# Neighbour sums as products with a dense adjacency matrix in a four-layer graph network on one Trainium2 core

## The chip, the cores and the metric

The kernel runs on one core of one Trainium2 chip. The metric is the device time of one execution, in microseconds (us), lower is better. The kernel before was executed three times: 7453.2, 7444.28 and 7437.42 us, median 7444.28.

The engines are named as in the profile: PE is the matrix engine (PEld its loads of the stationary operand), DVE is VectorE, ACT is ScalarE, POOL is GpSimd, SP is SyncE, which here only issues transfers. DMAs issued by SP go through the hardware queue (q1), those issued by POOL through the software queue (q0).

## What is computed

Four graph layers over one graph of 3125 nodes and 53125 edges (both directions of 25000 random pairs, and one self edge per node), sorted by destination. Every node has 256 features. Everything is f32.

```python
x = _layernorm(x + typed_attention(x, ..., node_type_4, edge_type_8, src, dst))
x = _layernorm(x + _L1(x, ..., src, dst))       # convolution, then top-2 of 64 experts, then a batch norm
x = _layernorm(x + _L2(x, edge_index, ...))     # linear layer on x + neighbour sum, then a batch norm
x = _layernorm(x + _L3(x, edge_index, edge_type_3, edge_attr_32, ...))  # three relational passes

# the neighbour sum of _L1
h = feats * jax.lax.rsqrt(deg_out)[:, None]
m = jax.ops.segment_sum(h[src], dst, num_segments=n) * jax.lax.rsqrt(deg_in)[:, None]
x = m @ W_gc + b_gc + (feats @ W_res + b_res)

# the neighbour sum of _L2
agg = jax.ops.segment_sum(x[src], dst, num_segments=N)
h = jnp.einsum('nf,hf->nh', x + agg, W) + b

# the edge part of _L3, the same in all three passes
ew = edge_attr @ edge_w + edge_b
```

Both neighbour sums are products of one and the same 3125 x 3125 matrix, which counts the edges from a source to a destination, with a 3125 x 256 matrix of features.

## The kernel before, in words

The nodes stand in 25 tiles of P = 125 rows, the edges in 425 tiles of 125. A "slot" is one edge tile seen from one window of nodes: an edge tile whose destinations lie in two windows takes two slots. `slot_tables` (L194) makes the tables of slots once, in two turns: for windows of 125 nodes (450 slots), and of 50 nodes (490 slots, used in the relational passes). A turn finds the edge tile of each slot on DVE, makes one-hot columns `pick` from it (L284), and PE picks from each edge table with five products per table (L365).

The program is a chain of blocks. Each block gives every engine its own list of instructions, semaphores order them within the block, and a block ends with a barrier over all engines. So one block's time adds to the next one's, and within a block the slowest engine or queue counts. The order is: `constants`, `slot_tables`, `project` (L370), `attention_scores`, `segment_softmax`, `weighted_messages`, `attention_output`, `row_norm` "norm0", `graph_sum` "sum1", `conv_and_router` (L1142), `route`, `experts`, `combine`, `batch_norm`, "norm1", `graph_sum` "sum2", `linear` (L1607), `batch_norm`, "norm2", `split_edge_product` (L1676), and three times `relation_pass` (L1777) and `relation_mix`.

The parts that the change touches:

- `row_norm` (L1018) normalizes 25 tiles on DVE (L1049). For norm0 it also multiplies each tile by 1/sqrt(out degree) into `scaled` (L1053). SP writes the 25 tiles to a table in DRAM in five transfers (L1067).
- `graph_sum` (L1091), twice, 450 slots each: ACT copies row numbers (L587), POOL issues one indirect transfer for each slot, which gathers the 125 source rows of 1 KB (L577), DVE makes a 125 x 125 one-hot from the destinations (L611), PE multiplies one-hot and rows (L1119, f32, for which the trace shows two instructions to a product), and DVE adds the result to the tile's place in `acc` (L829). A ring of 10 buffers stands between them.
- `conv_and_router` scales each tile of `acc` by 1/sqrt(in degree) (L1177), puts it beside the node's own features, transposes four 128-column pieces on PE (L1227), copies them out on ACT (L1204) and multiplies with both weights into one bank (L1236).
- `linear` adds `acc` and the nodes on DVE (L1633), transposes (L1655), copies out (L1643), and multiplies with two 128-row pieces of the weights (L1663).
- `split_edge_product` writes the edge attributes as the sum of three bf16 numbers, in six parts, to a table `attr_parts` that the relational passes read. It works in 10 steps of 85 x 2000 numbers. Per step: SP loads 0.66 MB (L1706), ACT makes the upper part, a copy of it and the middle part (L1740, L1742, L1745), DVE does the two subtractions and a copy (L1765, L1772, L1774), another copy is POOL's in even and DVE's in odd steps (L1751, L1768), and SP stores 1.99 MB (L1719). A ring of 3 buffers.

Of the kernel before, what the change touches and what calls it, by code (L numbers as in the profile page):

```python
# [28 lines left out]
P = 125  # L29
# [14 lines left out]
PACK = 64  # L44
JC, JP = 5, EDGE_TILES // 5
# [148 lines left out]
def slot_tables(nc, c):  # L194
# [6 lines left out]
    with ExitStack() as ctx:  # L201
        def sb(name, shape, dt=F32):
# [5 lines left out]
        border_i, border = sb("border_i", [JP, WINS], I32), sb("border", [JP, WINS])  # L208
        past = sb("past", [JP, JC, WINS])
        key = sb("key", [WINS, 1])  # L210
        slot_i, slot = sb("slot_i", [128, WSLOTS], I32), sb("slot", [128, WSLOTS])
        passed = sb("passed", [WINS, WSLOTS])
        tile = sb("tile", [128, WSLOTS])
        edge_tile = sb("edge_tile", [128, WSLOTS])
        row_i = sb("row_i", [128, JC], I32)
        row_f = sb("row_f", [128, JC])
        pick = sb("pick", [JP, JC, WSLOTS])
        dst_s, val = sb("dst_s", [P, WSLOTS]), sb("val_s", [P, WSLOTS])
# [3 lines left out]
                 (WIN, WINS, WSLOTS, ["dst", "src", "t3"])]  # L222
# [4 lines left out]
        with nc.Block() as block:  # L227
# [19 lines left out]
            @block.gpsimd  # L247
            def _(pool):
                pool.iota(slot_i[:, :], [[1, WSLOTS]], base=0, channel_multiplier=0).then_inc(pool_done, 1)
                pool.iota(row_i[:, :], [[JP, JC]], base=0, channel_multiplier=1).then_inc(pool_done, 1)  # L250
                pool.iota(border_i[:, :], [[1, WINS]], base=0, channel_multiplier=0).then_inc(pool_done, 1)

            @block.vector
            def _(v):
# [10 lines left out]
                for n in ("before", "after"):  # L265
                    do(v.tensor_tensor(flt[n][:, :, :], flt["dst"][:, :, :], flt[n][:, :, :], ALU.is_equal))
                    do(v.tensor_scalar(flt[n][:, :, :], flt[n][:, :, :], -1.0, 1.0, ALU.mult, ALU.add))
                n_picked = 0
                for turn, (width, tiles, slots, tables) in enumerate(kinds):
# [11 lines left out]
                    do(v.tensor_scalar(tile[:, 0:slots], c.ps[7][:, 0:slots], -1.0, None, ALU.add))  # L281
# [6 lines left out]
                    if turn == 0:  # L288
                        do(v.tensor_copy(c.tile_row[0:1, :, 0:RING], by_round))
                    if turn == 1:  # L290
# [38 lines left out]
                    else:  # L329

                        do(v.tensor_copy(dst_s[:, :], taken("dst")))
                        do(v.scalar_tensor_tensor(out=dst_s[:, :], in0=t_of, scalar=-float(WIN), in1=dst_s[:, :],
                                                  op0=ALU.mult, op1=ALU.add))
                        do(v.tensor_scalar(val[:, :], dst_s[:, :], float(WIN - 1), None, ALU.is_le))
# [1338 lines left out]
PARTS = 3  # L1673


def split_edge_product(nc, c):  # L1676

# [520 lines left out]
```

## Time and profile before

| | us |
|---|---|
| median of three executions | 7444.28 |
| the profiled execution, its time | 7465.3 |
| its span | 7463.5 |
| POOL busy in the span | 3961.6 (53%) |
| DVE busy | 3902.2 (52%) |
| PE busy | 5158.5 (69%) |
| mean granted TensorE clock | 0.733 of full speed |

Times in the rows are us from the start of the span. A row of groups reads: line, engine, operation, output tile and input tiles, shapes, count; then busy us and mean ns of one; then the idle time of the engine just before these instructions, and what ended it. A row of windows reads: the stretch and its length, then for PE, PEld, DVE, ACT and POOL the busy us with the number of instructions, then the granted clock as a share of 2.4 GHz, the mean busy share of the 16 DMA engines, and GB/s.

### The profile page before, as it was taken

The numbers are of one execution on the slowest core, as the hardware profiler recorded it, in microseconds if no ns is written. First come the engines' busy times: TensorE is split into PE (matmuls) and PEld (weight loads), VectorE is DVE, ScalarE is ACT, GpSimd is POOL, SyncE is SP. The second block draws the span as 40 slices with busy tenths as digits, with TensorE's granted clock in tenths as the row PEclk, the third lists the DMA queues.
The fourth block names the chain that finished last, engine by engine and source line by source line (L and its number), as shares of the span: only waits on it lengthen the run. The fifth ranks groups of instructions, "written<-read, shape, count | busy, mean of one in ns | idle before, by whom it ended". The sixth has DMA issues, their size and how long they took to land. (4 is left out here: it accounts for less than half of the span.)

```text
span 7463.5 us, 126777 instructions
## 1 busy us (share of the span) xinstructions
PE 5158.5 (69%) x22926; PEld 3649.4 (49%) x22927; DVE 3902.2 (52%) x9808; ACT 1383.6 (19%) x4189; POOL 3961.6 (53%) x3193
## 2 busy tenths in 40 slices
PE   6996777367775777559935777307778777777775
PEld 4994444133352333448822333206666666666665
DVE  4334666566654443422215444426766676666765
ACT  0111222011100000212200000122332233223331
POOL 0004878388826777020034777007884688648880
PEclk9996666555575555779965555658989889888888
DMA  2333333333313333068832333134453455435451
GB/s 55 117 117 94 85 85 85 93 82 82 83 32 82 85 85 81 4 196 261 263 97 67 85 85 85 53 129 117 118 118 90 107 118 119 102 96 119 119 117 57
DMA packets 817530, 757.98 MB, mean 102 GB/s; under 512 B 501195, under 2 KB 689325, under 8 KB 816903
## 3 DMA queue, kind: packets, MB, share of 16 engines
q0 software_dynamic: 406400, 410.10, 22.6%
q1 hardware_dynamic: 407900, 343.64, 15.7%
q10 hardware_dynamic: 3130, 3.20, 0.1%
q8 instruction: 28, 0.46, 0.0%
q14 instruction: 72, 0.58, 0.0%
HBM read 647.16 MB, written 105.85 MB: 101 GB/s over the span
## 5 line engine op out<-in xcount | busy, mean ns | idle before, releaser
L1812 POOL DMA_INDIRECT rel_got<-x_table,tile_src x1275 | 1602.5, 1257 | 712.5 <-issue 248.7
L1874 PE MATMUL banks<-rel_hot,rel_msg 125*128 125x150 f32 x5880 | 1206.4, 334 | 304.4 <-ACT rel_msg L1846 302.2
L577 POOL DMA_INDIRECT sum_got<-x_table,sum_rows x900 | 1093.6, 1215 | 524.0 <-ACT sum_rows L587 294.0
L1119 PE MATMUL banks<-sum_got,sum_hot 125*125 125x256 f32 x1800 | 1075.3, 701 | 410.3 <-DMA sum_got<-x_table,sum_rows 245.6
L1874 PEld LDWEIGHTS banks<-rel_hot,rel_msg 125*128 125x128 f32 x5880 | 967.6, 220 | 399.0 <-DVE acc L1902 283.4
L829 DVE TENSOR_TENSOR acc<-acc,banks 125x256 f32 (+1 forms) x1350 | 570.2, 422 | 905.9 <-PE banks L1119 723.5
L577 POOL DMA_INDIRECT keys<-key_table,rows_a x450 | 548.4, 1219 | 764.8 <-issue 736.2
L1119 PEld LDWEIGHTS banks<-sum_got,sum_hot 125*125 125x125 f32 x1800 | 445.4, 309 | 1039.6 <-issue 742.7
L1846 ACT ACTIVATE rel_msg<-rel_prod 125x256 f32<-125x256 f32 x1470 | 612.8, 417 | 1406.7 <-DVE rel_prod L1915 1383.2
L1859 PE MATMUL banks<-ew_parts,rel_attr 99*125 99x256 bf16 x1470 | 468.2, 319 | 566.3 <-DMA rel_attr<-attr_parts 563.3
L1902 DVE TENSOR_TENSOR acc<-acc,banks 128x300 f32 x1470 | 685.4, 466 | 242.9 <-PE banks L1874 229.4
L1915 DVE TENSOR_TENSOR rel_prod<-rel_got,banks 125x256 f32<-125x256 f32 x1470 | 610.9, 416 | 375.8 <-PE banks L1861 189.4
L577 POOL DMA_INDIRECT got_b<-msg_table,rows_b x450 | 566.9, 1260 | 237.4 <-ACT rows_b L587 131.3
L879 PE MATMUL banks<-msg_b,hot_b 125*125 125x264 f32 x900 | 487.5, 665 | 224.6 <-DVE msg_b L903 204.1
L664 PE MATMUL banks<-nodes_b,hot_t 125*125 x900 | 459.0, 625 | 200.9 <-DVE prod L689 179.8
L1859 PEld LDWEIGHTS banks<-ew_parts,rel_attr 99*125 99x125 bf16 x1470 | 226.8, 154 | 649.1 <-issue 384.0
L879 PEld LDWEIGHTS banks<-msg_b,hot_b 125*125 125x125 f32 x900 | 220.3, 293 | 491.3 <-DVE msg_b L903 234.2
L1861 PE MATMUL banks<-ew_parts,rel_attr 96*125 96x256 bf16 x1470 | 447.9, 305 | 0.0
L1527 POOL DMA_INDIRECT chosen<-expert_table,pos x50 | 61.9, 1239 | 600.2 <-ACTq L1522 585.3
L664 PEld LDWEIGHTS banks<-nodes_b,hot_t 125*125 125x125 f32 x900 | 205.6, 284 | 352.6 <-issue 352.5
L587 ACT COPY sum_rows<-src_idx 125x2 int32 (+1 forms) x450 | 85.8, 192 | 1327.6 <-DMA sum_got<-x_table,sum_rows 1259.7
L689 DVE TENSOR_TENSOR prod<-keys,banks 125x256 f32<-125x256 f32 x450 | 189.6, 421 | 246.6 <-DMA keys<-key_table,rows_a 218.1
(329 smaller groups left out, 6830.1 us busy)
## 6 DMA issues: line engine op xcount, KB each, us to landing
w<-in_w SPq DMA_DIRECT2D x226, 512.0 KB
rel_attr<-attr_parts SPq DMA_DIRECT2D x1470, 46.9 KB
key_table<-stage SPq DMA_DIRECT2D x25, 1000.0 KB
msg_table<-stage SPq DMA_DIRECT2D x25, 1000.0 KB
rel_got<-x_table,tile_src POOLq DMA_INDIRECT x1275
attr_parts<-attr_split SPq DMA_DIRECT2D x10, 1992.2 KB
sum_got<-x_table,sum_rows POOLq DMA_INDIRECT x900, 4.2
xr<-row_table SPq DMA_DIRECT2D x113, 125.0 KB
```

The lines of the kernel that those rows point to most:

```text
L577: pool.indirect_dma_start(ring[:, r, :], None, table, bass.IndirectOffsetOnAxis(rows[:, r:r + 1], 0)).then_inc(filled[r], 16)
L664: pe.matmul(c.ps[2 + r % BUFS][0:P, 0:D], hot_t[:, r % 2, :], c.nodes_b[:, ds(t, 1), :].rearrange("p a d -> p (a d)"), start=True, stop=Tr ...
L829: v.tensor_tensor(to, to, part, ALU.add).then_inc(added, 1)
L879: pe.matmul(c.ps[r % BUFS][0:P, 0:W], hot[:, r, :], msg[:, r % BUFS, :], start=True, stop=True).then_inc(summed, 1)
L1119: pe.matmul(c.ps[r % BUFS][0:P, 0:D], hot[:, r, :], got[:, r, :], start=True, stop=True).then_inc(summed, 1)
L1812: pool.indirect_dma_start(got[:, t % TRING, :], None, table, bass.IndirectOffsetOnAxis(c.tile_src[:, t:t + 1], 0))\
L1846: a.activation(msg[:, r % BUFS, :], prod[:, r % BUFS, :], ACT.Relu).then_inc(msg_ready, 1)
L1859: pe.matmul(c.ps[n % EW][0:P, 0:D], attr[:, n % RING, 0, :], c.ew_parts[:, 0, :], start=True, stop=False)
L1861: pe.matmul(c.ps[n % EW][0:P, 0:D], attr[0:K, n % RING, 1, :], c.ew_parts[0:K, 1, :], start=False, stop=True).then_inc(scaled, 1)
L1874: mm = pe.matmul(c.ps[6 + r % 2][:, k * COLS:(k + 1) * COLS], msg[:, r % BUFS, k * 128:(k + 1) * 128], hot[:, r, :], start=True, stop=True)
L1902: v.tensor_tensor(to, to, c.ps[6 + n % 2][:, 0:KC * COLS].rearrange("p (g n) -> p g n", n=WIN), ALU.add).then_inc(added, 1)
L1915: v.tensor_tensor(prod[:, r % BUFS, :], flat(got[:, ds(k, 1), :]), c.ps[r % EW][0:P, 0:D], ALU.mult).then_inc(prod_done, 1)
```

## The change

1. `slot_tables` gets a third turn, for windows of 25 nodes: DWINS = 125 windows, DSLOTS = 550 slots. It makes three tables: `dense_low` (a source's number within its tile of 125), `dense_key` (25 x source tile + destination within the window, 0 to 624) and the window of each slot. 13 more DVE instructions on 85 x 625 numbers take each source apart into tile and rest.
2. A new block `adjacency_and_split` follows, before `project`. For each slot DVE makes two one-hots in bf16 from an int16 iota: `hot_low` (125 edges x 126) and `hot_cell` (125 x 650). PE multiplies them in two halves of 325 columns, adding up the slots of a window in two PSUM banks (four pairs of banks in turn). ACT copies each finished window (125 x 650 f32) to `adj_stage` and zeroes its banks; SP stores it to `c.adj` in DRAM (2600 bytes for each of 125 rows; 125 windows, 40.6 MB). All products are exact counts.
3. The attribute split moves into that block: all five copies and casts of a step are POOL's, with the step's loads and stores, which so go through the software queue. DVE keeps the two subtractions, and does them after each group of 50 slots. The ring has 2 buffers in place of 3. `split_edge_product` is gone.
4. `dense_sum` takes the place of `graph_sum` twice. SP reads the adjacency in 14 transfers (12 of 125 x 20 x 325 f32, 2 of 125 x 5 x 325; 1300 bytes a row; a ring of 3). PE multiplies 128 feature columns of a node tile (stationary) with 500 adjacency columns (moving: 20 pieces of 25 columns, 1300 bytes apart): 300 products of 500 columns and 50 of 125, f32. Its result is the transposed sum, 128 x 2 x 3125, which ACT copies out.
5. norm0 scales the nodes in place for that product, and norm0 and norm1 write no table. `conv_and_router` takes its columns of the transposed sum without a transpose (two transposes a tile in place of four), puts the two products into two halves of a bank, and scales by 1/sqrt(in degree) behind the product. `linear` multiplies sum and nodes one after the other (four products a tile in place of two).
6. One more `clear_semaphores`, a barrier over all engines, after the new block.

```diff
+def dense_sum(nc, c, name, x, acc):
+    WIDE, B = 20, 3
+    chunks = [(w, min(WIDE, DWINS - w)) for w in range(0, DWINS, WIDE)]
+    units = [(k, half) for k in range(len(chunks)) for half in range(2)]
...
+                for u, (k, half) in enumerate(units):
+                    w, n = chunks[k]
+                    if u >= B:
+                        sp.wait_ge(used, u - B + 1)
+                    sp.dma_start(adj[:, u % B, 0:n, :], c.adj[w:w + n, :, half * DHALF:(half + 1) * DHALF]
+                                 .rearrange("w p n -> p w n")).then_inc(loaded[u % B], 16)
...
+                    for h in range(first, last):
+                        at = (h - first) * DWIN
+                        for o in range(KC):
+                            mm = pe.matmul(c.ps[k % 2 * KC + o][:, 0:n * DWIN], x[:, h, o * 128:(o + 1) * 128],
+                                           adj[:, u % B, 0:n, at:at + DWIN], start=(h == 0), stop=(h == NODE_TILES - 1))
+                    mm.then_inc(used, 1)
...
+                for k, (w, n) in enumerate(chunks):
+                    a.wait_ge(used, 2 * k + 2)
+                    for o in range(KC):
+                        a.copy(acc[:, o, w * DWIN:(w + n) * DWIN], c.ps[k % 2 * KC + o][:, 0:n * DWIN]).then_inc(kept, 1)
...
+def adjacency_and_split(nc, c):
+    B, S = 2, 4
...
+                for n in range(len(steps) + 2):
+                    if n >= 2:
+                        keep(n - 2)
+                    if 1 <= n <= len(steps):
+                        lower(n - 1)
+                    if n < len(steps):
+                        upper(n)
...
+                for win in range(DWINS):
+                    sp.wait_ge(taken, win + 1)
+                    sp.dma_start(c.adj[win], stage[:, win % S, :]).then_inc(kept[win % S], 16)
...
+                    act.wait_ge(placed, stop)
+                    if win >= S:
+                        act.wait_ge(kept[b], 16 * (win // S))
+                    act.copy(stage[:, b, :].rearrange("p (h n) -> p h n", h=2), banks(b)).then_inc(taken, 1)
...
+                        pe.wait_ge(hots, 2 * (s + r) + 2)
+                        pe.wait_ge(cleared, win + 1)
+                        for h in range(2):
+                            mm = pe.matmul(c.banks[0:P, ds((win & (S - 1)) * 1024 + h * 512, DHALF)], hot_low[:, r, 0:P],
+                                           hot_cell[:, r, h * DHALF:(h + 1) * DHALF], start=False, stop=True,
+                                           skip_group_check=True)
+                        mm.then_inc(placed, 1)
...
+                for n in range(len(steps) + 1):
+                    if n == 0:
+                        body(0, 0)
+                    with v.Fori(max(n * TURNS, 1), (n + 1) * TURNS) as i:
+                        body(i * RING, i)
+                    split(n)
```

```diff
 graph_layers:
         slot_tables(nc, c)
+        adjacency_and_split(nc, c)
+        clear_semaphores(nc, c)
         project(nc, c)
...
-    row_norm(nc, c, "norm0", c.nodes_b, c.x_table[0], scale=c.rout)
+    row_norm(nc, c, "norm0", c.nodes_b, None, scaled=c.nodes_b, scale=c.rout)
...
-            graph_sum(nc, c, "sum1", c.x_table[0], acc)
+            dense_sum(nc, c, "sum1", c.nodes_b, acc)
...
-    row_norm(nc, c, "norm1", c.nodes_b, c.x_table[1])
+    row_norm(nc, c, "norm1", c.nodes_b, None)
...
-        graph_sum(nc, c, "sum2", c.x_table[1], acc)
+        dense_sum(nc, c, "sum2", c.nodes, acc)
```

What moves on the engines shows in the order of the built programs, at three places. POOL first, where its list had nothing between the first iotas of the slot tables and the gathers of the attention scores. Before, the row after the iotas is a branch:

```order
L249 IOTA slot_i 128x490
L250 IOTA row_i 128x5
L251 IOTA border_i 85x63
L227 UNCONDITIONAL_BRANCH
L630 UNCONDITIONAL_BRANCH
L577 DMA keys<-key_table,rows_a 125x256 x10
```

and now the split's first steps stand there (`attr_in` is a step's input, `attr_split` its six bf16 parts, `in_attrT` and `attr_parts` lie in DRAM):

```order
L264 IOTA border_i 85x125
L240 UNCONDITIONAL_BRANCH
L1751 UNCONDITIONAL_BRANCH
L1753 IOTA cell_iota_i 125x650
L1757 DMA attr_in<-in_attrT 85x2000 x2
L1783 CAST attr_split<-attr_in 85x16x125
L1786 COPY attr_split<-attr_split 85x16x125 x2
L1774 CAST attr_split<-attr_in 85x16x125
L1776 COPY attr_split<-attr_split 85x16x125
L1783 CAST attr_split<-attr_in 85x16x125
L1786 COPY attr_split<-attr_split 85x16x125 x2
L1757 DMA attr_in<-in_attrT 85x2000
```

So a step has five copies in a row on one engine, and the load of a later step stands behind them in the same list. DVE is the second place, at the end of the first 50 slots and the start of the next in the new block:

```order
L1885 COMPARE_AND_BRANCH
L1866 TENSOR_TENSOR attr_in<-attr_in,attr_split 85x2000
L1885 UNCONDITIONAL_BRANCH
L1885 ISA
L1878 ISA
L1878 TENSOR_SCALAR hot_low<-cell_iota,dense_low 125x126
L1880 REGISTER_ALU
L1880 TENSOR_SCALAR hot_cell<-cell_iota,dense_key 125x650
```

The subtraction, which waits for POOL's cast, stands ahead of the next 50 slots' one-hots. In the kernel before, the same subtraction had only the split's own work around it. The third place is PE in the first neighbour sum. Before (one turn of the loop over slots, behind its first ten products):

```order
L1119 MATMUL banks<-sum_got,sum_hot 125x256 x10
L117 UNCONDITIONAL_BRANCH
L117 ISA
L1116 ISA
L1118 REGISTER_ALU
L1119 MATMUL banks<-sum_got,sum_hot 125x256
```

and now, without a loop:

```order
L1171 MATMUL banks<-sum_adj,nodes_b 128x500 x300
L1171 MATMUL banks<-sum_adj,nodes_b 128x125 x50
```

450 products that each wait for a gather become 350 that stand behind 14 transfers.

## Rows read from the trace of the kernel before

**Rows 1.** Windows, one for each stage or piece of one.

```profile
2281.00:2970.00 689.00, 537.83 (x900) 222.68 (x900) 293.75 (x901) 42.38 (x221) 546.70 (x450) 0.50 0.35 84
3992.00:4681.00 689.00, 537.51 (x900) 222.70 (x900) 291.23 (x901) 42.79 (x225) 546.86 (x450) 0.50 0.35 84
4803.00:5031.00 228.00, 0.00 (x0) 0.00 (x0) 57.05 (x39) 55.09 (x30) 17.96 (x5) 0.50 0.30 120
4855.00:4980.00 125.00, 0.00 (x0) 0.00 (x0) 32.73 (x21) 32.57 (x18) 11.85 (x3) 0.50 0.32 131
4786.00:4801.00 15.00, 0.00 (x0) 0.00 (x0) 0.00 (x0) 0.00 (x0) 0.00 (x0) 0.50 0.34 121
...
3260.00:3830.00 570.00, 509.59 (x3157) 414.94 (x3156) 116.58 (x337) 128.09 (x452) 3.44 (x3) 0.95 0.78 239
...
1440.00:2080.00 640.00, 443.96 (x821) 200.97 (x820) 393.63 (x1231) 101.28 (x615) 515.35 (x410) 0.56 0.36 86
5045.00:5700.00 655.00, 476.26 (x2866) 414.52 (x2866) 454.27 (x1050) 199.31 (x478) 524.73 (x418) 0.89 0.50 118
4681.00:4726.00 45.00, 40.21 (x200) 33.74 (x200) 20.11 (x51) 9.20 (x25) 0.00 (x0) 0.90 0.03 9
```

**Rows 2.** Groups by line in the first neighbour sum, 2281 to 2970.

```profile
L577 POOL DMA_INDIRECT sum_got<-x_table,sum_rows x450 | 546.7, 1215 | 297.0 <-ACT sum_rows L587 181.5 <-issue 99.3 <-PE banks L1119 16.1
L1119 PE MATMUL banks<-sum_got,sum_hot 125*125 125x256 f32 x900 | 537.8, 701 | 198.5 <-DMA sum_got<-x_table,sum_rows 122.9 <-DVE sum_hot L611 63.0 <-DVE acc L829 7.3
```

**Rows 3.** Timeline at the borders of norm0, norm1 and the sums: start, us, instruction

```profile
2271.13 0.35 DVE L1053 TENSOR_SCALAR norm_scaled<-nodes,rout  x1
...
2280.48 0.57 ACT L587 COPY sum_rows<-src_idx 125x2 int32<-125x2 int32 x5 [35.80 <-PEq L2162]
...
3960.27 9.52 DVE L1049 TENSOR_SCALAR nodes<-nodes_b,norm_mv,norm_rstd 125x256 f32<-125x256 f32 x25
...
3991.89 0.57 ACT L587 COPY sum_rows<-src_idx 125x2 int32<-125x2 int32 x5 [32.07 <-PEq L2162]
```

**Rows 4.** Timeline of the second turn of the slot tables, DVE and PE

```profile
78.28 0.19 DVE L270 TENSOR_SCALAR border<-border_i 85x63 f32<-85x63 int32 x1 [0.15 <-DVE ends L328]
...
87.19 8.53 PE L365 MATMUL banks<-pick,flt_dst 85*125 85x490 f32 x10 [4.06 <-DVEq L286]
95.51 1.19 PE L362 MATMUL banks<-ident,flt_src 85*125 85x85 f32 x5
...
106.90 0.60 DVE L343 CAST tile_src<-banks 125x425 int32<-125x425 f32 x1
```

**Rows 5.** DMA queues, 1430 to 1462, while POOL gathers and SP loads: packets, MB, share

```profile
q1 hardware_dynamic: 2850, 2.90, 35.9%
q0 software_dynamic: 2475, 2.52, 34.8%
```

**Rows 6.** Timeline of the split, DVE and POOL

```profile
4815.09 2.24 DVE L1765 TENSOR_TENSOR attr_in<-attr_in,attr_split 85x2000 f32<-85x2000 f32 x1 [8.92 <-ACT attr_split L1740]
4815.12 3.94 POOL L1751 COPY attr_split<-attr_split 85x2000 bf16<-85x2000 bf16 x1 [138.48 <-ACT attr_split L1740]
...
4822.80 0.68 DVE L1768 COPY attr_split<-attr_split 85x2000 bf16<-85x2000 bf16 x1
...
4826.47 2.36 DVE L1774 COPY attr_split<-attr_split 85x2000 bf16<-85x2000 bf16 x1
```

**Rows 7.** Timeline of the first one-hots of the first sum, DVE

```profile
2287.30 2.27 DVE L611 TENSOR_SCALAR sum_hot<-iota,dloc 125x125 f32<-125x125 f32 x10
```

**Rows 8.** Groups by line of the whole span: a bf16 product, a copy from the banks

```profile
L1861 PE MATMUL banks<-ew_parts,rel_attr 96*125 96x256 bf16 x1470 | 447.9, 305 | 0.0
...
L520 ACT COPY stage<-banks 125x512 f32<-125x512 f32 x100 | 58.6, 586 | 111.1 <-PE banks L552 111.1
```

**Rows 9.** Timeline of the attention output, PE, f32 products back to back

```profile
2170.93 3.62 PE L1012 MATMUL banks<-wa_s,am 128*125 128x256 f32 x16
```

More of the change, by code:

```diff
@@ L355, in _ @@
                     pe.wait_ge(ask, 4 * turn + 2)
-                    pe.matmul(c.ps[7][:, 0:slots], c.ones[0:tiles, :], passed[0:tiles, 0:slots], start=True,
-                              stop=True).then_inc(mm_done, 1)
+                    if turn == 2:
+                        pe.transpose(c.ps[4][0:1, 0:tiles], key[0:tiles, :], c.ident[0:tiles, 0:tiles])
+                        for b in range(2):
+                            mm = pe.matmul(halves(3)[:, b, :], c.ones[0:tiles, :], in_halves(passed[0:tiles, 0:slots])[:, b, :],
+                                           start=True, stop=True)
+                        mm.then_inc(mm_done, 1)
+                    else:
+                        pe.matmul(c.ps[7][:, 0:slots], c.ones[0:tiles, :], passed[0:tiles, 0:slots], start=True,
+                                  stop=True).then_inc(mm_done, 1)
                     pe.wait_ge(ask, 4 * turn + 3)
@@ L363, in _ @@
                                                   c.ident[0:JP, 0:JP])
+                            elif turn == 2:
+                                for b in range(2):
+                                    mm = pe.matmul(halves(n)[0:P, b, :], flt[name][:, k, :],
+                                                   in_halves(pick[:, k, 0:slots])[:, b, :], start=(k == 0),
+                                                   stop=(k == JC - 1), skip_group_check=True)
                             else:
@@ L1701, in split_edge_product @@
-        with nc.Block() as block:
+        kept = [c.sem(f"adj_stored{b}") for b in range(S)]
+        w_load, w_chain, w_done, w_put, high, copies, rest, mid, low, mid_copy = (
+            c.sem(n) for n in ("edge_w_loads", "edge_w_chain", "edge_w_done", "edge_w_put", "attr_high", "attr_copies",
+                               "attr_rest", "attr_mid", "attr_low", "attr_mid_copy"))
+        made, iotas, hots, placed, taken, cleared = (
+            c.sem(n) for n in ("cell_iota_made", "cell_iota_chain", "adj_hots", "adj_placed", "adj_taken", "adj_cleared"))
@@ L1753, in _ @@
             @block.vector
             def _(v):
+                for b in range(S):
+                    v.memset(banks(b), 0.0).then_inc(cleared, 1)
                 do = Chain(v, w_chain)
@@ L1761, in _, with split @@
                 v.sem_inc(w_done, 1)
-                for n in range(len(steps) + 1):
+                make = Chain(v, iotas)
+                v.wait_ge(made, 1)
+                make(v.tensor_copy(iota_f[:, :], iota_i[:, :]))
+                make(v.tensor_copy(iota_s[:, :], iota_f[:, :]))
+                def split(n):
                     if n < len(steps):
@@ L2056, in program @@
         c.sem = sem
[L2057 removed]
+        c.banks = outer.enter_context(nc.psum_tensor("banks", [128, 4096], F32))
+        c.pair = [c.banks[:, k * 1024:(k + 1) * 1024] for k in range(4)]
         c.ps = [c.pair[k // 2][:, k % 2 * 512:(k % 2 + 1) * 512] for k in range(8)]
```

330 lines of the change are left out of this document (187 added, 143 removed).

## Prediction

> **What bounds the kernel now.** I read the windows by stage first, since blocks stand one behind the other and each has its own limit. Both neighbour sums take 689 us, the split 228 us [rows 1]. In a sum the groups show why: 450 gathers of 1.215 us keep POOL busy for 547 of 689 us, the f32 products keep PE busy for 538, at 701 ns an instruction and a granted clock of 0.50 of full, the lower of two levels [rows 1, 2]. Nothing there is at its peak; the row of gathers sets the pace, at 1.53 us a slot. In the split no engine is busy for over 60 us and the DMA engines are at 0.30; in its steady part they move 131 GB/s at a share of 0.32, which is 5 engines of 16 [rows 1]. So the change takes out 2 x 689 + 228 = 1606 us, and the question is what the new block and the dense sums take.
>
> **How fast the new transfers go.** All of them have 125 rows (the adjacency) or 85 (the split). What SP stored with 125 rows of 1 KB went at 121 GB/s and a share of 0.34, and the split's 85 rows of about 8 KB at 131 and 0.32 [rows 1]: both 5 engines' worth. The adjacency's rows have 1300 bytes on the way back and 2600 on the way out, so between these: 123 and 128 GB/s. Its size is 125 x 125 x 650 x 4 = 40.6 MB, so 330 us for a reading and 317 us for the writing. The worst price by a row is that of the experts' weights, 239 GB/s at 0.78 of 16 engines, or 19.2 GB/s an engine [rows 1]: five give 96 GB/s, 423 us a pass. The best is the 131: 310 us.
>
> **The terms**, against the profiled execution (7465.3 us, 21 above the median).
>
> *Taken out:* 2 x 689 = 1378 and 228. The stretch from norm0's last DVE instruction to the first sum is 9 us, and from norm1's (3960.27 + 9.52) to the second sum 22 us [rows 3]; they are the stores of the tables, now gone. I leave 3 us for two barriers: 28 us.
>
> *Third turn of the tables:* the second turn runs from 78.3 to 107.5 us, 29 us [rows 4]. At 550 slots for 490 that is 33, and where its third table took 5 transposes (1.2 us), the new turn has 10 products more, at 8.3 us for ten [rows 4]: 40. The 13 instructions that split the source are on 625 columns; by 0.50 to 0.67 us for such forms they are near 9 (an estimate from the 0.60 us of a 425-column cast [rows 4]). Together 49, all on the path.
>
> *The build.* Four chains run side by side.
> DMA: 317 us of stores on the hardware queue, while the software queue moves the split's 27.2 MB. When POOL's gathers and SP's loads ran together, the queues took 35.9% and 34.8% of 16 engines at once, 71% in all or 11 engines [rows 5], so they mostly use different ones. I take 13% of stretching for the rest, as an estimate: 358, and 15 for start and last store, 373.
> DVE: ten one-hots of 125 columns took 2.27 us, 0.23 each [rows 7]; a 16-bit copy of 2000 columns took 0.68 us [rows 6], 0.34 ns a column. A 650-column one-hot in 16-bit form is then some 0.16 + 0.17 to 0.22, the 126-column one 0.15, less the overlap that the row of ten shows: I take 0.45 a slot, 248 us for 550 (0.36 at best; 0.75 at f32 pace). The 20 subtractions of 2.24 us [rows 6] are 45. And POOL's copies hold DVE up: next to a two-input subtraction of 2.24 us a POOL copy took 3.94, so some 1.7 alone, and the DVE copy that ran beside a POOL copy took 2.36 us where one alone took 0.68 [rows 6]. Fifty POOL copies at 1.75, not shared with DVE, are 88. Sum 381.
> The Trainium skill ("SBUF — State Buffer", section "SBUF: two separate sides") says that a VectorE instruction in a 2-port mode or with two SBUF inputs and a GpSimd instruction exclude each other for the whole instruction; this speaks against moving all copies to POOL beside 16-bit one-hots. By that rule the vector side is 381, without it 293, and the trace agrees with it (2.36 against 0.68 us).
> PE: 1100 bf16 products of 325 columns; by the 305 ns of one of 256 [rows 8], at most 0.39 each, 426 in all; back to back at half the f32 price some 160. It is likely to hide.
> ACT: 125 windows by two passes over 650 columns, each near 0.74 by the 586 ns for 512 [rows 8]: 185, hidden; if ACT's ring of four waited for its stores, that is the DMA term, already in.
> Two chains of 373 and 381 that wait on each other through rings give more than either: 410. Bounds 355 (best one-hot) to 557 (0.75 a slot, with 45, 88 and a start of 11). One more barrier: 2.
>
> *Each dense sum:* loads 330, with the first load and last products outside the overlap, 345. PE must do 600 instructions of 500 columns and 100 of 125. Sixteen f32 instructions of 256 columns took 3.62 us at the upper level [rows 9], 0.226 each, so 0.44 for 500 and 0.11 for 125: 276 us, or 80% of the 345, hidden. Bounds 325 (131 GB/s) to 438 (19.2 GB/s an engine). Twice: 690.
>
> *linear:* 25 tiles by 4 more instructions of 0.226 [rows 9] = 23, on the path since PE was busy for 40 of 45 us [rows 1]; 24 with its waits. *conv_and_router:* two transposes fewer, an ACT copy and a DVE instruction more for each tile: 0 (from -7 to +10), since PE has most of the work there and the additions are beside it.
>
> Sum: 7465.3 - 1378 - 228 - 28 + 49 + 410 + 2 + 690 + 24 = 7006, less 21: **6985 us** by the median.
>
> **Rivals.**
> *R1, the split does not run beside the build.* With 2 buffers, POOL waits in one list for load, DVE and store of a step. One step laid end to end: 2.66 MB at 131 GB/s is 20.3 us, 2 of issue, five copies 8.8, two subtractions 4.5, and up to 20 of waiting for DVE to finish its 50 slots: 55.6, ten times 556. DVE waits for POOL's cast ahead of its next group. For it: the order of DVE, shown above, and a ring of 2. Against: 50 slots take 22 us of one-hots, long enough for most of a step's transfers. 7006 + 146 - 21 = 7131.
> *R2, PE at its lower level in the dense sums.* At that level ten instructions of 490 columns took 8.32 us from start to start [rows 4], so 0.85 for 500: 532, with the first load 559 a sum. For it: the attention messages keep PE busy for 444 of 640 us at a granted clock of 0.56. Against: the relational pass with 476 of 655 has 0.89, the experts with 510 of 570 have 0.95 [rows 1], and a PE at the lower level would be busy all the time. 7006 + 428 - 21 = 7413.
> *R3, the loads use more than five engines,* so PE bounds the sums at 290 each and DVE the build at 381: 7006 - 110 - 29 - 21 = 6846. For it: the gathers get more from the engines; against: both rows of 85 and 125 rows show five [rows 1]. The Trainium skill ("DMA: Bandwidth & Descriptors", section "Why a DMA increments its semaphore by 16 and not by 1") says that a transfer uses as many engines, up to 16, as divide its outermost sizes, which for 125 is 5. By it the sums stay at 345; both rows of shares agree.
> *R4, slower than before: the moving operand in pieces.* Each wide product reads 20 pieces of 25 columns, 1300 bytes apart; no row shows such a read, so its price per piece is bounded only by zero below. It decides from where a sum takes 345 + 237 = 582 us, less 27 of start 555 over 700 instructions: 0.79 us each, 0.40 above the 0.39 mean, 20 ns a piece at the upper level. If R2 holds as well, 1.7 ns a piece is enough. Time then: over 7459; at 30 ns a piece a sum takes 0.99 x 700 + 27 = 720 us, and the kernel 7735.
> *That the change does not do what it says:* the gathers are gone from POOL's list, so that is excluded.
>
> **How the numbers follow.** Forecast 0.52, R1 0.18, R2 0.10, R3 0.10, R4 0.04, and 0.06 between these. The range is from 6815 (R3 with the better build) to 7265 (R1 with one slow sum, 7131 + 93, and 40 for the rest); it leaves out R2 and R4 and a little more. A measurement can tell 0.2%, 15 us, from no change. Only R2 comes near to it, 31 us below the median; a fifth of it may end within that 15 us. So faster 0.94, the same 0.02, slower 0.04. The likeliest case alone spans 6880 to 7190.
>
> **What would show it.** In the changed profile: the new block between the tables and `project` near 410 us, stores of adj all along at a share of 0.35 to 0.6, DVE busy for most of it; L1878 and L1880 together at 0.45 us a slot. Wrong if DVE idles long before L1866 (R1), if PE in the dense sums shows no idle time for its loads (R2 with a clock of 0.50, R3 with 1.00). The dense sums near 345 us each with 122 GB/s and a DMA share near 0.33, PE waiting for the loads at a clock near 1.00, and L1171 at 0.39 us mean; at over 0.8 R4 is right. 3 us between norms and sums, 69 us for `linear`.

## The result and the profile after

The changed kernel takes 7314.31 us (median of 4, 7312.9 to 7317.29) against 7445.98 (median of 4, 7437.42 to 7453.2): a ratio of 0.9824, interval 0.9807 to 0.9841. It is faster by 132 us, 1.8%. The forecast was 6985 us, a gain of 460, in a range from 6815 to 7265, so the direction held and the size did not: 7314 lies above the range. The profiled execution took 7317.3 us.

The windows of the new profile, one for the build, two for the dense sums, one each for `conv_and_router` and `linear` (they answer to [rows 1]):

```profile
158.00:874.00 716.00, 317.86 (x1100) 166.38 (x1100) 401.11 (x1130) 178.27 (x251) 112.74 (x71) 0.61 0.31 95
3022.00:3387.00 365.00, 291.33 (x700) 130.71 (x700) 0.00 (x0) 6.50 (x14) 0.00 (x0) 0.89 0.32 112
4398.00:4766.00 368.00, 291.53 (x700) 130.80 (x700) 0.00 (x0) 6.76 (x14) 0.00 (x0) 0.89 0.31 111
3387.00:3506.00 119.00, 73.78 (x400) 60.35 (x400) 29.08 (x78) 39.68 (x128) 0.51 (x4) 0.96 0.02 7
4766.00:4834.00 68.00, 62.85 (x300) 53.13 (x300) 16.80 (x51) 16.60 (x50) 0.00 (x0) 0.95 0.02 6
```

Against the sum's terms: the build 716 us for 410, so 306 of the missing time is there. The dense sums 366 and 368 for 345 each, 44 more. `conv_and_router` 118 for 108, 10 more. `linear` 68 for 69. The third turn of the tables made that block 49.8 us longer, for 49. The ends of norm0 and norm1 gave back 31 for 28. These differences come to 357 us, and the profiled execution missed the sum's 7006 by 311: the stages that the change does not touch took some 43 us less together than before (more on this under b1).

In the build no engine is busy for more than 401 of 716 us, and the DMA engines are at 0.31. The groups of that window show who waits:

```profile
L1840 PE MATMUL banks<-hot_cell,hot_low 125*125 125x325 bf16 x1100 | 317.9, 463 | 376.1 <-issue 296.5 <-DVE hot_cell L1880 31.8 <-DVE hot_low L1878 28.3
L1880 DVE TENSOR_SCALAR hot_cell<-cell_iota,dense_key 125x650 bf16<-125x650 int16 x550 | 227.9, 414 | 0.0
L1878 DVE TENSOR_SCALAR hot_low<-cell_iota,dense_low 125x126 bf16<-125x126 int16 x550 | 188.1, 342 | 282.7 <-PE banks L1840 280.5
...
L1825 ACT COPY adj_stage<-banks 125x650 f32<-125x650 f32 x125 | 87.6, 701 | 510.0 <-PE banks L1840 493.9 <-DMA adj<-adj_stage 16.1
```

DVE waits for PE (280.5 us), ACT waits for PE (493.9), and PE waits for "issue", that is for nothing that another engine or a transfer does (296.5 us). The timeline of PE shows the form of it. One turn of the loop is ten slots, 20 products:

```profile
197.48 1.03 PE L1840 MATMUL banks<-hot_cell,hot_low 125*125 125x325 bf16 x4 [1.72 <-DVE hot_cell L1880]
203.76 4.71 PE L1840 MATMUL banks<-hot_cell,hot_low 125*125 125x325 bf16 x16 [5.24 <-issue]
209.33 1.37 PE L1840 MATMUL banks<-hot_cell,hot_low 125*125 125x325 bf16 x4 [0.86 <-DVE hot_cell L1880]
215.63 4.53 PE L1840 MATMUL banks<-hot_cell,hot_low 125*125 125x325 bf16 x16 [4.93 <-issue]
```

Sixteen products, a short gap, four products, then some 5 us of nothing. 8 and 2 slots is how the class `Rows` loads the window numbers into PE's registers (line 156): eight values, then two, since PE needs the window for the address in the banks and for the wait on `cleared`. The view of one source line shows these loads on PE's own queue (PEldq), here with those of the attention scores (`tile_row`), as least, median and greatest ns of one:

```profile
L156 PEldq TENSOR_LOAD <-dense_row x110: 549/2424/8766, 157.8 to 846.1; - x110
...
L156 PEldq TENSOR_LOAD <-tile_row x90: 517/1288/2051, 1397.1 to 2070.9; - x90
```

The profile before had the same kind of load, on the same engine, in the attention scores:

```profile
L152 PEldq TENSOR_LOAD <-tile_row x90: 517/1278/2112, 631.2 to 1310.3; - x90
```

Half of these are eight-value loads of near 2 us, half two-value loads of 0.52, and the median of such a line lies between the two kinds. 55 of each would be some 140 us. In the build the 110 loads take 325 us in sum (added up over the trace's records). Taken by kind, the median is 4.09 us for eight values and 1.86 for two, where the loads of the attention scores have 1.95 and 0.52.

That is theory A: PE's list of instructions, with its register loads, bounds the build. Its rivals are B, the split on POOL and the one-hots on DVE hold each other up (R1), and C, the stores on five DMA engines.

### The profile page after: what moved, and what is told of

It is laid out like the page before. It is cut to its first block and busy times, and to the rows that moved or that the text cites. A ratio compares the mean times of both kernels' runs of the same rounds, so it can differ in the third digit from the quotient of the medians.

```text
span 7315.5 us, 122365 instructions
## 1 busy us (share of the span) xinstructions
PE 5018.9 (69%) x23751; PEld 3670.9 (50%) x23752; DVE 3678.1 (50%) x9133; ACT 1438.6 (20%) x4037; POOL 2920.5 (40%) x2359
## 5 line engine op out<-in xcount | busy, mean ns | idle before, releaser
L1925 POOL DMA_INDIRECT rel_got<-x_table,tile_src x1275 | 1572.4, 1233 | 1232.5 <-POOLq L2283 581.9
L1840 PE MATMUL banks<-hot_cell,hot_low 125*125 125x325 bf16 x1100 | 317.9, 463 | 376.1 <-issue 296.5
L1840 PEld LDWEIGHTS banks<-hot_cell,hot_low 125*125 125x125 bf16 x1100 | 166.4, 174 | 528.2 <-issue 526.8
L1171 PE MATMUL banks<-sum_adj,nodes 125*128 125x500 f32 (+1 forms) x700 | 291.5, 577 | 115.5 <-DMA sum_adj<-adj 115.5
L1171 PE MATMUL banks<-sum_adj,nodes_b 125*128 125x500 f32 (+1 forms) x700 | 291.3, 577 | 111.0 <-DMA sum_adj<-adj 111.0
L1878 DVE TENSOR_SCALAR hot_low<-cell_iota,dense_low 125x126 bf16<-125x126 int16 x550 | 188.1, 342 | 282.7 <-PE banks L1840 280.5
```

The lines of the kernel that those rows point to most:

```text
L1171: mm = pe.matmul(c.ps[k % 2 * KC + o][:, 0:n * DWIN], x[:, h, o * 128:(o + 1) * 128], adj[:, u % B, 0:n, at:at + DWIN], start=(h == 0), st ...
L1840: mm = pe.matmul(c.banks[0:P, ds((win & (S - 1)) * 1024 + h * 512, DHALF)], hot_low[:, r, 0:P], hot_cell[:, r, h * DHALF:(h + 1) * DHALF], ...
L1925: pool.indirect_dma_start(got[:, t % TRING, :], None, table, bass.IndirectOffsetOnAxis(c.tile_src[:, t:t + 1], 0))\
```

## The experiments

### e1: the adjacency alone

```diff
-                for n in range(len(steps) + 2):
-                    if n >= 2:
-                        keep(n - 2)
-                    if 1 <= n <= len(steps):
-                        lower(n - 1)
-                    if n < len(steps):
-                        upper(n)
...
-                    split(n)
...
             graph_layers(nc, c)
+            split_edge_product(nc, c)
```

> The attribute split goes back to its own block behind norm2, as in the kernel before (228 us there); the adjacency is built alone. Theory A (PE's two loads of window numbers into registers in every turn of ten slots, 110 loads, 325.5 us in all in the changed kernel, with the products idle meanwhile): the build takes 640 to 670 us, kernel 7460 to 7490. Theory B (the split and the one-hots hold each other up): the build falls to 400 or less, kernel near 7230. Theory C (stores on five DMA engines): 330 to 400 as well, since only the 40.6 MB of the adjacency are left.

7510.55 us. The build's window, with POOL idle and DVE at 301:

```profile
158.00:807.00 649.00, 317.94 (x1100) 167.29 (x1100) 300.87 (x1106) 178.37 (x251) 0.50 (x1) 0.61 0.20 63
```

The build's 649 us are within theory A's 640 to 670. The kernel's time is 20 us above A's 7460 to 7490, and the stages outside the change were 34 us longer than in the changed kernel. With a DMA share of 0.20, no wait of ACT for a store and no split at all, neither B nor C can be what holds the build at 649. The split costs the build the other 67 us, and saves its own block of 228. The register loads are 282 us in sum here, so 43 of the 67 us go with loads that are slower beside the split.

### e2: the same without register loads

```diff
-                wins = Rows(pe, "adj_win", c.dense_row, DWINS - 1)
...
-                        win = wins.at(i, r)
+                        win = 2 * i + r // 5
```

> PE takes the window of a slot from its place (five slots to a window, 110 windows, so the matrix is not the graph's) in place of loading it; the address in the banks is still worked out in registers, the split and all 125 stores stay. Theory A: the build falls from 716 to between 400 and 440 us, kernel near 7020. Theory B: it stays over 650. Theory C: it stays near 700, or falls little.

7164.5 us; the build takes 557 us. The matrix is not the graph's, and ACT copies 110 windows in place of 125 and loads no register either, so the 159 us that the build lost are not all PE's loads; e7 is the cleaner test. Theory A was right that the loads cost much, and wrong on where the build would then end (400 to 440 expected). The waits in its window:

```profile
POOL attr_split L1783 <- DMA attr_parts<-attr_split: 257.3, 8, 42.7
...
ACT adj_stage L1824 <- DMA adj<-adj_stage: 170.9, 60, 16.3
```

and its window as a whole:

```profile
158.00:715.00 557.00, 251.53 (x1100) 152.57 (x1100) 382.58 (x1130) 157.09 (x221) 137.57 (x71) 0.70 0.41 122
```

Now POOL waits 257 us for the split's stores and ACT 171 us for the adjacency's. The two queues together have 0.41 of 16 engines, 6.6 of them, and 122 GB/s. So a part of theory C holds: behind PE's loads, the transfers are the next thing that the build waits for.

### e3: thin stores

```diff
-                    sp.dma_start(c.adj[win], stage[:, win % S, :]).then_inc(kept[win % S], 16)
+                    sp.dma_start(c.adj[win][0:5], stage[0:5, win % S, :]).then_inc(kept[win % S], 16)
...
+                for win in range(DWINS):
+                    sp.dma_start(c.adj[win], stage[:, win % S, :]).then_inc(w_put, 16)
```

> During the build only 5 of 125 rows of each window are stored; the full 125 stores follow at the end of the block from whatever stands in the buffers (so the matrix is not the graph's), some 317 us more. Read up to the last product: theory C says it ends after some 400 us. Theory A with loads that the stores slow down (median 2.42 us against 1.29 in the attention scores): loads fall to 1.25 us on average, the last product comes after some 530 us. Theory A without that: after some 700 us.

7503.64 us with the full stores at the end. The build up to its last product, and the loads:

```profile
158.00:701.00 543.00, 309.41 (x1100) 164.43 (x1100) 405.90 (x1130) 177.06 (x250) 114.82 (x71) 0.68 0.16 50
```

```profile
L156 PEldq TENSOR_LOAD <-dense_row x110: 518/1750/7353, 158.1 to 698.2; - x110
```

The last product comes after 543 us (530 expected), and the loads fall to 176 us in sum from 325. As many stores were issued as before, each of 5 rows and 13 KB instead of 125 rows and 317 KB. So what makes a register load on PE slow is what the stores move, and not the number of stores issued. The loads' 149 us less are most of the 173 that the build lost.

### e4: one-hots and split, nothing else

```diff
-                            v.wait_ge(placed, s + r - RING + 1)
+                            v.wait_ge(hots, 2 * (s + r - RING) + 2)
...
-                            mm = pe.matmul(c.banks[0:P, ds((win & (S - 1)) * 1024 + h * 512, DHALF)], hot_low[:, r, 0:P],
...
-                for win in range(DWINS):
-                    sp.wait_ge(taken, win + 1)
+                sp.wait_ge(low, len(steps))
+                sp.wait_ge(taken, S)
+                for win in range(DWINS):
```

> No products, no copies of windows, no stores during the build: only the one-hots on DVE and the split on POOL and DVE; 125 stores of zeros follow (some 317 us). It measures the vector side that the prediction put at 381 us. Theory A: the split's last step ends 380 to 420 us after the block's start. Theory B: after more than 600 us, as now.

```profile
158.00:555.00 397.00, 0.00 (x0) 0.00 (x0) 391.15 (x1130) 3.80 (x5) 123.22 (x71) 1.00 0.21 64
```

```profile
551.27 2.23 DVE L1848 TENSOR_TENSOR attr_split<-attr_in,attr_split 85x2000 bf16<-85x2000 f32 x1
```

7357.77 us, with the stores of zeros behind the split. DVE is busy for 391 of 397 us, and the last subtraction ends 396 us after the start of the block (380 to 420 expected by theory A): the vector side is 396 us, forecast 381. DVE waits for POOL for 3.5 us in all, so POOL's chain of ten steps keeps up with it. With e1, theory B (R1) is out as what holds the build.

### e5 and e6: transfers cut so that more DMA engines serve them

```diff
-                    sp.dma_start(adj[:, u % B, 0:n, :], c.adj[w:w + n, :, half * DHALF:(half + 1) * DHALF]
+                    for p0, p1 in ((0, 112), (112, P)):
+                        sp.dma_start(adj[p0:p1, u % B, 0:n, :], c.adj[w:w + n, p0:p1, half * DHALF:(half + 1) * DHALF]
```

> Each load of the adjacency in a dense sum goes as two transfers, of 112 and of 13 rows, in place of one of 125. Theory: 125 rows keep five engines busy, 112 keep sixteen and 13 keep thirteen busy; then the load is no longer the bound, PE is (276 us of products by the rows at the upper level). Each sum falls from 366 to between 285 and 300 us, the kernel by 130 to 160 us to some 7170. If the memory or something else, and not the number of engines, limits the load, the sums stay near 366.

7157.68 us. The first dense sum's window:

```profile
3016.00:3307.00 291.00, 270.79 (x700) 124.75 (x700) 0.00 (x0) 7.29 (x16) 0.00 (x0) 0.96 0.67 140
```

Both sums take 290 us, and PE is busy for 271 of them: the number of DMA engines was the limit, and PE is the next one. The share of 0.67 is a mean over times with and without a load under way. In slices of 5.5 us, as tenths of 16 engines, most show 9 where a load runs:

```profile
DMA  9995996099529932994599149927980699050006
```

e6 adds the same cut for the adjacency's stores, and 80 and 5 rows for the split's:

```diff
+                    for p0, p1 in ((0, 112), (112, P)):
+                        sp.dma_start(c.adj[win, p0:p1], stage[p0:p1, win % S, :]).then_inc(kept[win % S], 16)
```

> As the run before, and the stores of the adjacency go as 112 and 13 rows, the split's loads and stores as 80 and 5. Theory A2 (a register load on PE waits while stores read the buffers, so 325 us of loads fall to near 176 as in the run with thin stores): the build falls from 716 to 560 to 620 us. If the slowing comes from the number of stores issued and not from the time that they take, it stays at 700 or rises.

7046.23 us; the build takes 596 us, within the expected 560 to 620.

```profile
159.00:755.00 596.00, 308.88 (x1100) 164.23 (x1100) 415.01 (x1130) 178.27 (x251) 123.94 (x91) 0.66 0.38 114
```

```profile
L156 PEldq TENSOR_LOAD <-dense_row x110: 517/1921/10008, 158.7 to 740.3; - x110
```

The register loads take 219 us in sum, with twice as many stores issued and the same bytes moved by more engines. By kind their medians are 2.44 us for eight values and 0.54 for two. So the bytes alone do not make a load slow either. e3 and e6 have in common that less time passes with a store under way; that this is the cause is likely, and not shown.

### e7: one word for ten windows

```diff
-                        win = wins.at(i, r)
+                    pe.load(steps_reg, at)
+                    word = pe.snap(steps_reg, min_val=0, max_val=(1 << 16) + (DWINS - 1))
...
+                        if r == 0:
+                            win = pe.snap(word & 127, min_val=0, max_val=DWINS - 1)
+                        else:
+                            win = pe.snap(win + ((word >> (6 + r)) & 1), min_val=0, max_val=DWINS - 1)
```

> The changed kernel with its ten window numbers of a turn packed into one 17-bit word (first window, and nine bits that say where the next begins), so that PE loads one value in a turn in place of 8 and 2, and unpacks in registers. Theory A: the 110 loads of 325 us become 55 of some 0.5 us, 30 us; the build falls to 540 to 570 us, where stores on five engines bound it (as in the run without register loads, 557). Rival: the unpacking in registers costs as much again, over 650.

7154.89 us; the build 548 us (540 to 570 expected):

```profile
158.00:706.00 548.00, 416.64 (x1100) 169.76 (x1100) 412.57 (x1130) 178.37 (x251) 122.81 (x71) 0.98 0.41 124
```

The loads are now 55, of 48 us in sum:

```profile
L1842 PEldq TENSOR_LOAD <-dense_row x55: 296/777/1537, 158.2 to 673.6; - x55
```

The graph's own matrix is built here, and in the build nothing but PE's way to its window numbers differs, so this is the cleanest evidence for theory A: 168 us from one change in how PE learns ten small numbers. The loads themselves fell by 277 us. Not all of it comes back, since PE now unpacks the word in its list: its products are busy for 417 us, for 318 (e11 prices this).

### e8 and e9: all together, and the copies back on ACT

e8 is e5, e6 and e7 in one.

> All three together. Theory: the build is bound by DVE (381 us forecast, 396 measured to the last subtraction without products) and by PE's list of register instructions (some 0.65 us a slot): 400 to 450 us; dense sums 290 each; kernel 6870 to 6950. If the split holds the build (POOL's chain), it stays over 520 and the kernel over 7000.

6952.10 us, ratio 0.9344 (0.9329 to 0.936). The dense sums take 290 us each as expected; the build takes 497 us where 400 to 450 were expected, and the kernel's time is just above the expected 6870 to 6950. Its groups:

```profile
L1857 PE MATMUL banks<-hot_cell,hot_low 125*125 125x325 bf16 x1100 | 415.9, 501 | 71.7 <-DVE hot_cell L1897 36.4 <-DVE hot_low L1895 18.5 <-issue 9.5
L1897 DVE TENSOR_SCALAR hot_cell<-cell_iota,dense_key 125x650 bf16<-125x650 int16 x550 | 230.3, 419 | 0.0
L1895 DVE TENSOR_SCALAR hot_low<-cell_iota,dense_low 125x126 bf16<-125x126 int16 x550 | 206.9, 376 | 68.4 <-PE banks L1857 67.2
```

DVE is busy for 412 of 497 us, and its one-hots take 376 and 419 ns where undisturbed ones take 0.26 and 0.39 us. The changed kernel's timeline shows what stretches them, first POOL, then DVE:

```profile
217.34 1.88 POOL L1783 CAST attr_split<-attr_in 85x2000 bf16<-85x2000 f32 x1
```

```profile
217.37 2.04 DVE L1880 TENSOR_SCALAR hot_cell<-cell_iota,dense_key 125x650 bf16<-125x650 int16 x1
219.32 1.88 DVE L1878 TENSOR_SCALAR hot_low<-cell_iota,dense_low 125x126 bf16<-125x126 int16 x1
```

A one-hot that starts beside a POOL copy lasts as long as the copy. e9 gives the copies to ACT, at every eleventh window:

```diff
-                    pool.tensor_copy(parts[:, b, 0, :, 0, :], a[:, b]).then_inc(high, 1)
+                    act.copy(parts[:, b, 0, :, 0, :], a[:, b]).then_inc(high, 1)
...
+                    if win >= 8 and win % 11 == 8:
+                        n = win // 11
+                        if 1 <= n <= len(steps):
+                            lower(n - 1)
+                        if n < len(steps):
+                            upper(n)
```

> The run with everything together (build 497 us, kernel 6952), and the split's five copies of a step are ACT's again, at every eleventh window; POOL only issues the split's transfers. Theory (POOL's copies and DVE's one-hots exclude each other): the one-hots fall from their present mean to near 0.26 and 0.39 us, DVE loses 60 to 90 us of its busy time and the build falls to 410 to 440 us, the kernel to 6870 to 6900. If the exclusion is not what bounds the build now, but PE's list of register instructions, it stays within 20 us of 497. If ACT comes too late for the windows, it rises.

6939.97 us, ratio 0.9318 (0.9301 to 0.9335), the lowest time of a version that computes the reference, 374 us below the changed kernel. It is 12 us below e8, and the intervals of the two ratios overlap. Its groups:

```profile
L1858 PE MATMUL banks<-hot_cell,hot_low 125*125 125x325 bf16 x1100 | 414.9, 501 | 64.3 <-DVE hot_cell L1898 38.6 <-ACT banks L1839 11.8 <-DVE hot_low L1896 11.0
L1898 DVE TENSOR_SCALAR hot_cell<-cell_iota,dense_key 125x650 bf16<-125x650 int16 x550 | 212.0, 385 | 0.0
...
L1896 DVE TENSOR_SCALAR hot_low<-cell_iota,dense_low 125x126 bf16<-125x126 int16 x550 | 141.9, 258 | 127.6 <-PE banks L1858 126.6
```

Two answers in one. The one-hots fell from 795 to 643 ns a slot, 84 us in all by 550 slots, near the 88 that the prediction gave to the exclusion of POOL and DVE. (Neighbours overlap a little; DVE's busy time fell by 69 us.) But the build fell by 8 us only, to 489: DVE now waits 126.6 us for PE. The time that DVE got back from POOL's copies is no use while PE's list sets the pace. The starts of PE's weight loads, two to a slot, show PE's pace there:

```profile
300.67 0.30 PEld L1858 LDWEIGHTS banks<-hot_cell,hot_low 125*125 125x125 bf16 x2 [0.47 <-issue]
301.40 0.33 PEld L1858 LDWEIGHTS banks<-hot_cell,hot_low 125*125 125x125 bf16 x2 [0.43 <-issue]
302.17 0.30 PEld L1858 LDWEIGHTS banks<-hot_cell,hot_low 125*125 125x125 bf16 x2 [0.43 <-issue]
```

0.73 to 0.77 us a slot, with nothing waited for between.

### e11: the list shortened

The edit, against e9:

```diff
-                    word = pe.snap(steps_reg, min_val=0, max_val=(1 << 16) + (DWINS - 1))
...
+                        win = 2 * i + r // 5
```

> The run with the split's copies on ACT (build 489 us), but the window of a slot follows from its place (five slots to a window, 110 windows, so the matrix is not the graph's): no load and no unpacking, fewer register instructions on PE. If PE's list of register instructions bounds that build, it falls to 390 to 430 us (DVE busy for some 400 less its waits), the kernel near 6870. If DVE or the transfers bound it, it stays within 20 us of 489.

6830.42 us. The build:

```profile
158.00:537.00 379.00, 226.56 (x1100) 155.35 (x1100) 305.73 (x1130) 242.04 (x271) 26.86 (x41) 0.84 0.59 177
```

It takes 384 us with the last stores, 105 less than e9 and a little under the expected range (390 to 430). PE's list was the bound in e9: the loading and unpacking of window numbers still cost some 100 us. (As in e2, the matrix is not the graph's, ACT copies 110 windows for 125, and its own loads are gone; in e9 ACT waited for PE for 205 us, so that these were not its bound.) Whether a version that computes the reference can reach this, by a fixed number of slots to a window, was not tried.

### e10 and b1: two questions left over

```diff
+                    for p0, p1 in ((0, 1), (1, P)):
+                        sp.dma_start(c.adj[win, p0:p1], stage[p0:p1, win % S, :]).then_inc(kept[win % S], 16)
```

> The changed kernel with each window's store in two transfers: row 0, which is in the partition that holds the window numbers that PE loads, and rows 1 to 124. If the loads wait because the stores read the same partition, the 110 loads fall from 325 us to 150 to 200 and the build to 560 to 640. If any store slows them, they stay at 325 or rise (124 rows go by four engines, some 25% longer), and the build stays at 700 or more.

7295.14 us; build 685, loads 291 us in sum:

```profile
L156 PEldq TENSOR_LOAD <-dense_row x110: 518/1934/11979, 157.9 to 812.6; - x110
```

Between both expectations. By kind, the median is 3.82 us for eight values (4.09 in the changed kernel) and 1.00 for two (1.86), and single loads took up to 12 us. That a store reads the partition of the window numbers cannot be the whole cause: in e3 row 0 was stored as often as in the changed kernel, with as many bytes, and the loads still fell to 176 us. How a store slows a load of registers stays open.

```diff
+        c.adj = nc.dram_tensor("adj", (125, P, 650), F32, kind="Internal").ap()
```

> The kernel before, with the 40.6 MB of the adjacency allocated in DRAM ahead of the other tables and one row written, nothing else. The changed kernel's three relational passes took 677, 674 and 672 us where before they took 684, 684 and 683, and two attention stages 6 us less each, some 38 us in all. If the place of the tables in DRAM makes that difference, it shows here too (7405 to 7420); if not, the time stays at 7445.

7443.84 us, no change. So this table's place in DRAM does not make the kernel faster. But the gain is not scatter alone. Added up over all the stages that the change does not touch, the three kernels with the split as a block of its own have 5421 us (before), 5403 (b1) and 5412 (e1); the changed kernel has 5378, and the ten others, which all split the attributes in the build, have 5372 to 5385. The relational passes are the larger part: 684, 684 and 683 us before, 677, 674 and 672 in the changed kernel. e1 builds the matrix and does not have the gain, so it comes with the moved split, by a cause that no run shows.

## Why the prediction was wrong

**The step that failed** is the build's PE chain: "1100 bf16 products of 325 columns ... It is likely to hide." The build took 716 us, outside even the stated bounds of 355 to 557. The step priced the products (from 160 to 426 us; they measured 318) and left out everything else in PE's list: two loads of registers in each turn, and the register instructions and two waits of each slot. The trace of before had the price: the eight-value load on PE took near 2 us in the attention scores. 55 x (2.0 + 0.52) = 140 us, added to the 318 of products, gives 458 for PE alone, the longest chain of the four, and by the prediction's own 160 to 426 it is 300 to 566. The other part could not be read from the profile before: in the build the loads took 325 us and not 140, because the stores' traffic slows them (e3, e6). PE's queue stops at a load while the rings behind it are only ten slots deep, so little of it was covered: to 318 us of products come 376 of idle time (296.5 in PE's own list, 77 in waits for DVE and ACT), and some 25 us lie behind the last product.

**DMA of the build.** "They mostly use different ones", from 35.9% and 34.8% at once [rows 5]: the 13% of stretching was too little for these transfers. With the register loads gone, e2 showed 0.41 of 16 engines for both queues and the build at 557 us, where I had 373 for this chain. A packet of the split's 8 KB rows took 0.32 us in the kernel before, on the hardware queue; on the software queue it took 0.39 us in e4, alone, and 0.50 in e2, beside the adjacency's stores. [rows 5] was of gathers of 1 KB rows. Had PE been free, this term alone would have missed by over 100 us. From e7 to e8, which differ in the number of engines for each transfer, the build fell by 51 us.

**DVE of the build** was right: 396 us in e4 against 381, an undisturbed pair of one-hots every 0.46 us in e4 against 0.45, 88 us forecast for the exclusion and 84 found. (The build's lower bound was added up wrongly: with the best one-hot DVE is 342 us and not 355, and the DMA chain of 373 was above both. Nothing hangs on it.) The rule of the Trainium skill ("SBUF — State Buffer", section "SBUF: two separate sides") that a VectorE instruction in a 2-port mode and a GpSimd instruction exclude each other agrees with the traces (a one-hot of 2.04 us beside a copy of 1.88). It was right and hardly mattered for the time while PE was the bound: without it (e9) the build fell by 8 us.

**Each dense sum** was undersized, by 21 and 23 us. The loads ran at 118 GB/s in the steady part, for 123, which is 14 us. And I gave 15 us to the ends: the first load of 3.2 MB takes 30 us with PE idle from 3021.6 to 3051.2, and the products behind the last full load (its own and those of the two small ones) take another 32:

```profile
3354.82 31.98 PE L1171 MATMUL banks<-sum_adj,nodes_b 125*128 125x500 f32 x148 [2.27 <-DMA sum_adj<-adj]
```

PE's pace was near the forecast: 291 us of products, where [rows 9] had given 276, at a granted clock of 0.89 where near 1.00 was forecast. So R2 did not happen, R4 neither: e5, with PE as the bound, had 271 us of products for 276 forecast without any price for the 20 pieces of 25 columns.

**R3** was right in what it would take and wrong that it would happen here: with more engines the sums take 290 us, as R3 said, to the microsecond. The Trainium skill's rule ("DMA: Bandwidth & Descriptors", section "Why a DMA increments its semaphore by 16 and not by 1") says that a transfer uses the largest number up to 16 that divides its outermost sizes. The trace agrees in both directions: a share of 0.33, five engines, for 125 rows, and 0.9 and more while a load runs with 112 and 13. That rule was the cheapest gain in this case, and the prediction only used it to defend a number.

**conv_and_router** cost 10 us, the upper bound given: the additions on ACT and DVE were not beside PE's work (PE is busy for 74 of 119 us, where it was busy for 80 of 108). **Tables, linear, norms**: 49.8 for 49, 23 for 24, 31 for 28.

**R2** was the rival nearest in time (7413, 99 us above the measured time; **R1** lies 183 below), and neither is the cause. No rival had PE's list of instructions in it.

## What to carry to other kernels

When work moves to an engine that addresses by data, write out that engine's whole list for one turn, with register loads and register instructions, and price it like work; a queue that stops at a load is not hidden by a ring shallower than the stop. Ten small numbers were cheaper here as one packed word than as ten registers, and unpacking them had its own price. Look at the outermost size of each large transfer: 125 rows as 112 and 13 brought the same loads from 118 to 213 GB/s (in the first 30 us of e5's first sum) and the sum from 366 to 290 us, for a few lines of code.

## What the runs showed of the hardware that I had not expected

- A load of registers from SBUF on PE takes 0.30 us at least for one value, 0.52 for two and near 2 for eight, and the engine's products stop meanwhile. While stores moved 317 KB windows out of SBUF, the medians were 4.09 us for eight values and 1.86 for two, and single loads took up to 8.8; with 13 KB stores they fell back (325 to 176 us in sum). The Trainium skill ("Runtime: NRT & Kernel Launch", section "Instruction fetch mechanics") puts a register load, of those that the runtime issues, at some 200 ns a register. The undisturbed loads here are a little above it, 1.95 us for eight or 0.24 a register, and the disturbed ones far above.
- PE's pace can be that of its list and not of its clock: the products' mean is 501 ns both in e8, at a granted clock of 0.99, and in e9, at 0.52:

```profile
158.00:655.00 497.00, 415.87 (x1100) 169.48 (x1100) 411.69 (x1130) 178.36 (x251) 123.87 (x91) 0.99 0.46 137
```

```profile
158.00:647.00 489.00, 414.92 (x1100) 169.57 (x1100) 342.94 (x1130) 266.42 (x301) 29.66 (x41) 0.52 0.47 139
```
